# Routing a token to its expert inside the loop of the second attention, with fixed regions per expert

## The chip, the cores and the metric

The kernel runs on one core of a Trainium2 chip. The metric is the device time in microseconds (us) of one execution; the median of three runs of the kernel before is 1037.84 us (1036.01 to 1039.11).

## The reference

The input is x of shape (32, 128, 128): 32 sequences of 128 tokens with 128 features, and a context of 32 x 120 tokens. Two layers follow each other, each a cross-attention and a feed-forward part:

```python
x = x + tanh(g_xattn[0]) * xattn0(layernorm(x), ctx, mask, bias)   # 16 heads of 8
x = x + tanh(g_ffn[0]) * ffn0(layernorm(x))                        # ternary weights, 128 -> 512 -> 128
x = x + tanh(g_xattn[1]) * xattn1(layernorm(x), ctx)               # 16 heads of 64
x = x + tanh(g_ffn[1]) * moe(layernorm(x))                         # 8 experts, top 1
```

The last part is what the change is about. For each of the 4096 tokens it computes 8 logits, picks the expert with the largest (the first one where several tie), and returns that expert's output times its softmax probability:

```python
logits = x_flat @ w_gate + b_gate
route_p, route_idx = max(softmax(logits)), argmax(softmax(logits))
h = relu(x_flat @ W1[e] + b1[e]);  y[e] = h @ W2[e] + b2[e]
out = y[route_idx] * route_p
```

## The kernel before

Everything is written out by engine: TensorE (PE), VectorE (DVE), ScalarE (ACT), GpSimd (POOL) and the DMA queue of SyncE (SP) each have their own list of instructions, and semaphores tie them together. B is 32 sequences, L is 128 rows, S is 120 context rows, E is 8 experts, and BLOCKS is 39 (32 + 8 - 1), the number of blocks of 128 rows that the experts work through at most. `staged`, `staged_quads` and `staged_slots` run a body with stages of several sequences interleaved (sequence `it` in the scores, `it - 1` in the probabilities, `it - 2` in the output), most of it in a hardware loop.

The stages in order of time: a preparation of weights; the first attention (`attn0`, sequence by sequence, its bias of 240 KB x 4 loaded for each); the first feed-forward part (`ffn0`); the second attention (`attn1`); the routing; the experts.

In the first attention SP's list sets the loads: `load_seq(it)` issues the context of `it + 1`, the mask, four parts of the bias, each once DVE has used the part before in its buffer, and then x of `it + 2` (line 313). Ahead of that loop SP issues one DMA (line 357) that writes `blank` rows to all 39 blocks of the DRAM buffer `sorted_rows` (39 x 128 rows of 258 floats).

In the second attention PE computes, for sequence `it`: scores (line 743), transposes of the probabilities of `it - 1` (762), projections of two coming sequences (767 to 769), the output product of `it - 2` into bank 7 (820), more transposes, the key projection, which writes bank 7 again once DVE has read the output there, the product with the values (797), the value projection, and transposes of sequence `it + 4` into bank 7 (855, 856). ACT copies those as `xcT_hi` (1088) and DVE takes the rest `xcT_lo` (1383). DVE normalises sequence `it + 4`, takes maxima and subtracts them (1346, 1349), sums (1189, 1194), adds the output of `it - 2` to x (1366) and takes its statistics (`bn_stats`, 1183). POOL scales the probabilities (515), four times a sequence.

Routing starts when the second attention has ended: DVE turns all statistics into scales (`scales`), normalises 32 sequences into `rec` (1397), PE transposes them (870) and multiplies by `w_gate` (877), DVE picks experts for all tokens, PE counts and ranks (883 to 890), DVE turns ranks into rows of `sorted_rows` (`place`, 1460), and POOL scatters `rec` there with 32 indirect DMAs (554), 128 rows of 1032 bytes each. Experts start at whole blocks, so no two of them share one. Then SP loads blocks (`load_rows`, lines 399 and 406), all after the last scatter has landed, and PE runs 39 blocks through their expert (902 to 920); POOL scatters each result to the output (569). The wait that separates the parts:

```python
at_least(sp, ex["xT_pe"], it - 3)
sp.wait_ge(ro["placed"], 16 * B)
sp.dma_start(rows_n[:, slot, :], sorted_blocks[bass.ds(it, 1), :, 0:D]...)
```

## Time and profile before

| what | value |
|---|---|
| median of three runs | 1037.84 us |
| the profiled execution's own time | 1036.23 us |
| its span, first to last instruction | 1034.5 us |
| PE busy in the span | 851.7 us (82%) |
| DVE busy | 719.7 us (70%) |
| ACT busy | 523.0 us (51%) |
| POOL busy | 437.5 us (42%) |
| mean granted clock of PE, of full speed | 0.931 |
| bytes moved by DMA | 66.44 MB |

The span is what the trace shows from the first to the last instruction; the execution's own time is 1.7 us more and covers what lies around it. Busy times are sums over the span and say little about one stage. PE's two records for one product of 32-bit floats are counted as two instructions; a transpose has one. The granted clock is 1.00 at 2.4 GHz and 0.50 at 1.2 GHz.

### The profile page before, as it was taken

Reading aid. Unit: us, or ns where it says so; the run is one execution under the profiler, and the core shown is the slowest. Engines: PE = TensorE matmul, PEld = TensorE weight load, DVE = VectorE, ACT = ScalarE, POOL = GpSimd, SP = SyncE. Lnnn points to the kernel's source line nnn. Section 1 sums busy time; section 2 is a strip of 40 time slices with the busy share of each in tenths; the row PEclk is TensorE's granted clock in tenths of the full one; section 3 lists DMA queues with packets and bytes.
Section 4 is the critical chain, followed back from the end, with each engine's and each line's share of the span. In section 5 each row is a group of like instructions: output and inputs, shape, how many; then the busy total and the mean of one; then the engine's idle time right before and its main releaser. Section 6 shows DMA issues by size and latency. Waiting matters only on the chain. (4 is left out here: it accounts for less than half of the span.)

```text
span 1034.5 us, 27527 instructions
## 1 busy us (share of the span) xinstructions
PE 851.7 (82%) x8550; PEld 677.9 (66%) x8551; DVE 719.7 (70%) x1700; ACT 523.0 (51%) x1088; POOL 437.5 (42%) x560
## 2 busy tenths in 40 slices
PE   0648888888887799699999999999999971079995
PEld 0425555555555477489999999999998871046663
DVE  3648999999997577488878778888887743034442
ACT  1325666666665455276666666666666520023331
POOL 2436666666677222333333333333333413724443
PEclk9869999999999799799999999999999965579998
DMA  5675555555554200000000000000000011222221
GB/s 167 199 164 127 136 136 136 136 136 136 136 139 146 66 0 0 6 11 6 7 7 5 5 5 7 5 5 5 5 2 1 16 68 46 102 65 70 68 67 28
DMA packets 111130, 66.44 MB, mean 64 GB/s; under 512 B 77401, under 2 KB 106844, under 8 KB 110960
## 3 DMA queue, kind: packets, MB, share of 16 engines
q1 hardware_dynamic: 107584, 59.55, 22.6%
q0 software_dynamic: 2784, 6.33, 1.7%
q8 instruction: 25, 0.41, 0.2%
q14 instruction: 17, 0.14, 0.0%
q10 hardware_dynamic: 720, 0.00, 0.0%
HBM read 54.38 MB, written 11.93 MB: 64 GB/s over the span
## 5 line engine op out<-in xcount | busy, mean ns | idle before, releaser
L515 POOL TENSOR_TENSOR b_t<-b_t,rden 128x480 f32<-128x480 f32 x128 | 125.1, 987 | 271.4 <-DVE rden L1194 271.4
L487 POOL TENSOR_TENSOR b_t<-b_t,mx 128x480 f32<-128x480 f32 x128 | 126.1, 986 | 89.5 <-DVE mx L1225 89.1
L964 ACT ACTIVATE b_t<-b_t 128x480 f32<-128x480 f32 x128 | 77.6, 606 | 81.0 <-POOL b_t L487 80.8
L1029 ACT COPY prT<-bank 120x512 f32<-120x512 f32 x128 | 69.0, 590 | 93.9 <-PE bank L762 93.9
L1349 DVE TENSOR_TENSOR b_t<-bank,mx 128x480 f32<-128x480 f32 x128 | 84.2, 658 | 12.8
L1222 DVE TENSOR_TENSOR b_t<-bank,w_t 128x480 f32<-128x480 f32 x128 | 83.5, 653 | 13.6 <-PE bank L618 13.3
L958 ACT COPY prT<-bank 120x512 f32<-120x512 f32 x128 | 71.2, 582 | 32.1 <-PE bank L629 32.0
L1225 DVE TENSOR_REDUCE mx<-b_t 128x4 f32<-128x480 f32 x128 | 83.6, 653 | 4.4
L1346 DVE TENSOR_REDUCE mx<-bank 128x4 f32<-128x480 f32 x128 | 83.1, 649 | 2.7 <-PE bank L743 2.7
L1189 DVE TENSOR_REDUCE den<-b_t 128x4 f32<-128x480 f32 x128 | 82.3, 643 | 2.6 <-ACT b_t L1035 0.5
L1477 DVE TENSOR_TENSOR work<-bank,b_t 128x512 f32<-128x512 f32 x39 | 27.0, 692 | 81.7 <-PE bank L902 81.7
L767 PE MATMUL bank<-xcT_hi,w_hi 128*128 128x256 f32 (+1 forms) x256 | 78.4, 306 | 3.1 <-ACT proj_t L1041 2.1
L1035 ACT ACTIVATE b_t<-b_t 128x480 f32<-128x480 f32 x128 | 78.6, 617 | 1.8 <-DVE b_t L1349 1.6
L629 PEld LDWEIGHTS bank<-ident,b_t 128*120 128x120 f32 x512 | 56.8, 140 | 24.2 <-ACT b_t L964 21.1
L768 PE MATMUL bank<-xcT_lo,w_hi 128*128 128x256 f32 (+1 forms) x256 | 72.2, 282 | 0.0
L769 PE MATMUL bank<-xcT_hi,w_lo 128*128 128x256 f32 (+1 forms) x256 | 71.8, 281 | 0.0
L629 PE MATMUL bank<-ident,b_t 128*120 128x128 f32 x512 | 69.0, 278 | 0.0
L762 PE MATMUL bank<-ident,b_t 128*120 128x128 f32 x512 | 68.2, 276 | 0.2 <-POOL b_t L515 0.2
L743 PE MATMUL bank<-k,proj_t 64*128 64x120 f32 x1024 | 65.6, 278 | 0.4 <-ACT k L1048 0.3
L797 PE MATMUL bank<-prT,work 120*64 120x128 f32 x1024 | 63.0, 276 | 2.2 <-ACT prT L1029 2.2
L743 PEld LDWEIGHTS bank<-k,proj_t 64*128 64x128 f32 x1024 | 59.7, 188 | 6.3 <-issue 6.3
L820 PE MATMUL bank<-wo,o1T 128*128 128x128 f32 x512 | 62.5, 275 | 0.8 <-DVE o1T L1377 0.8
(211 smaller groups left out, 2044.8 us busy)
## 6 DMA issues: line engine op xcount, KB each, us to landing
w_t<-in_fside_Bx16xSxS SPq DMA_DIRECT2D x128, 240.0 KB, 2.8
sorted_rows<-blank SPq DMA_DIRECT2D x1, 5031.0 KB, 21.9
ctx_tok<-in_ctx SPq DMA_DIRECT2D x64, 60.0 KB, 1.9
work<-sorted_rows SPq DMA_DIRECT2D x39, 65.0 KB, 1.8
work<-sorted_rows SPq DMA_DIRECT2D x39, 64.0 KB, 1.9
rec<-in_x SPq DMA_DIRECT2D x32, 64.0 KB, 2.3
w_t<-in_L_ffn_W SPq DMA_DIRECT2D x1, 2048.0 KB, 8.9
b_t<-in_L_ffn_b SPq DMA_DIRECT2D x1, 2048.0 KB, 7.0
```

The source lines that it names most:

```text
L487: pool.tensor_tensor(s, s, mx[:, par, HB * j:HB * j + HB].unsqueeze(2).to_broadcast([L, HB, S]), ALU.subtract).then_inc(a["shifted"], 1)
L515: pool.tensor_tensor(p, p, rden[:, par, HB * j:HB * j + HB].unsqueeze(2).to_broadcast([L, HB, S]), ALU.mult).then_inc(s["normed"], 1)
L629: mm = pe.transpose(bank[4 + j % 2][0:S, n * L:n * L + L], sc[:, npar, HB * j + n, :], ident[:])
L743: mm = pe.matmul(bank[2 * g + r][:, n * S:n * S + S], q1[rows, here, n_, par, :], k1[rows, here, n_, par, :], start=(n == 0), stop=(n == H ...
L767: pe.matmul(b_, hi_l, hi_r, start=first_, stop=False, skip_group_check=True)
L964: act.activation(p, p, ACT.Exp).then_inc(a["exp"], 1)
L1035: act.activation(p, p, ACT.Exp).then_inc(c["exp"], 1)
L1189: dve.reduce_sum(den[:, par, cols], sc[:, par, cols, :], AX_X).then_inc(s["den"], 1)
L1222: dve.tensor_tensor(s, bank[j][:, 0:HB * S].rearrange("p (h s) -> p h s", h=HB), bias_t[:, par, HB * j:HB * j + HB, :], ALU.add).then_inc( ...
L1225: dve.reduce_max(mx[:, par, HB * j:HB * j + HB], s, AX_X).then_inc(a["max"], 1)
L1346: dve.reduce_max(m, s, AX_X).then_inc(c["max"], 1)
L1349: dve.tensor_tensor(sc[:, par, HB * j:HB * j + HB, :], s, m.unsqueeze(2).to_broadcast([L, HB, S]), ALU.subtract).then_inc(c["shifted"], 1)
```

## The change

Each expert gets a region of 4096 + 128 rows of its own in `sorted_rows`, so the row of a token no longer depends on how many tokens the experts before it receive: it is the region's start plus the number of earlier tokens of the same expert. The loop of the second attention now also does, for `old = it - 2`: DVE adds the output into a buffer `stage` of four slots instead of into x, and takes `bn_stats` and `bn_aggr` at once; POOL makes scale and shift from them (`route_scale`, four operations on 128 x 1); ACT normalises; PE transposes into bank 7, ACT copies. For a pair of sequences, in the even iteration: two products with `w_gate` into bank 7 on PE, the addition of the bias and `pick_expert` (five small operations) on DVE, one exponential on ACT. In the odd one: three small bf16 products on PE that give the ranks, `own_place` (seven small operations) on DVE, `count_rows` and `place_rows` on POOL, the last with two indirect DMAs. The scatter of a slot has to land before DVE writes the slot again. The loop ends five iterations behind the last sequence instead of two.

After the loop: one product counts rows by expert, a chain of 14 small operations on one partition of DVE gives for each block its expert and its row (`block_e`, `block_row`), and SP writes 128 blank rows behind the last row of each expert (eight DMAs, each with its row from a register load). SP's load of a block takes its row from a register load too. The one large DMA of blank rows at the start becomes one of 128 rows. x has a tensor of its own, and the weights that lay in `rec` have theirs.

```diff
+def staged_quads(eng, n, body, ahead, behind):
+
+    first, last = -(-behind // 4), (n - ahead) // 4
+    for it in range(-ahead, 4 * first):
...
+    for it in range(4 * last, n + behind):
...
+    REGION = NT + 128
+    SPARE = E * REGION
...
-            sp.dma_start(sorted_rows.rearrange("(j p) c -> p j c", p=128),
-                         blank[:].unsqueeze(1).to_broadcast([128, BLOCKS, REC])).then_inc(blanked, 16)
+            sp.dma_start(sorted_rows[SPARE:SPARE + 128, :], blank[:]).then_inc(blanked, 16)
...
+            sp.wait_ge(ro["tails"], 1)
+            for e in range(E):
+                tail = sp.value_load(e_tail[0:1, e:e + 1], min_val=0, max_val=SPARE - 128)
+                sp.dma_start(sorted_rows[bass.ds(tail, 128), :], blank[:]).then_inc(blanked, 16)
+            for n in range(4):
+                sp.wait_ge(placed[n // 2][n % 2], 16 * (B // 4))
+            sp.wait_ge(ro["blocks"], 2)
+            sp.wait_ge(blanked, 16 * (E + 1))
...
+                    at = sp.value_load(block_row[0:1, bass.ds(it, 1)], min_val=0, max_val=SPARE)
                     at_least(sp, ex["xT_pe"], it - 3)
...
+                    sp.dma_start(rows_n[:, slot, :], sorted_rows[bass.ds(at, 128), 0:D]
...
+                    at = sp.value_load(block_row[0:1, bass.ds(late, 1)], min_val=0, max_val=SPARE)
                     at_least(sp, rows_out[late_slot], (use + (slot - 2) // 4) * 16)
...
+                pool.wait_ge(ro["stats"], 2 * k + 2)
...
+                pool.tensor_tensor(r, v[:, 1:2], powers[:, 2:3], ALU.add).then_inc(ro["rstd"], 1)
+                pool.tensor_tensor(m, zero[:], v[:, 0:1], ALU.subtract).then_inc(ro["rstd"], 1)
+                pool.wait_ge(ro["rstd"], 4 * k + 1)
+                pool.tensor_tensor(r, r, powers[:, 1:2], ALU.pow).then_inc(ro["rstd"], 1)
+                pool.wait_ge(ro["rstd"], 4 * k + 3)
+                pool.tensor_tensor(m, m, r, ALU.mult).then_inc(ro["rstd"], 1)
...
+            def place_rows(pair, use, pp):
...
+                        pool.wait_ge(placed[pp][n], use * 16)
...
+                pool.wait_ge(ro["xn"], pair * 2 + 2)
+                pool.wait_ge(ro["gate"], pair * 3 + 3)
+                pool.wait_ge(ro["place"], pair * 4 + 4)
+                pool.tensor_tensor(held[:], powers[:, 0:1], powers[:, 0:1], ALU.add).then_inc(ro["held"], 1)
+                for n in range(2):
+                    pool.indirect_dma_start(out=sorted_rows,
+                                            out_offset=bass.IndirectOffsetOnAxis(ap=place[:, pp, n:n + 1], axis=0),
...
-            pool.wait_ge(ro["place"], 1)
-            pool.wait_ge(ro["rec"], B + 1)
-            pool.wait_ge(blanked, 16)
-            for b in range(B):
...
-                                        in_=rec[:, b, :], in_offset=None, bounds_check=BLOCKS * 128 - 1, oob_is_err=False
-                                        ).then_inc(ro["placed"], 16)
+                par, old, pair = slot % 2, it - 2, turn * 2 + slot // 2 - 2
+                if live(it, B):
+                    scale_probs(it, par, 0, c)
+                if live(old, B):
+                    route_scale(old, par)
...
+                    scale_probs(it, par, 1, c)
+                if par == 1 and live(pair, B // 2):
+                    count_rows(pair, slot // 2)
+                    place_rows(pair, turn - 1, slot // 2)
+                if live(it, B):
+                    scale_probs(it, par, 2, c)
+                    scale_probs(it, par, 3, c)
...
+                if par == 0 and live(pair, B // 2):
+
+                    pe.wait_ge(ro["xT"], pair * 2 + 2)
...
+                    for n in range(2):
+                        mm = pe.matmul(bank[7][:, 128 + n * E:128 + n * E + E], r_rowT[:, n, :], w_gate_t[:],
+                                       start=(n == 0), stop=(n == 1), skip_group_check=True)
+                    mm.then_inc(ro["l_pe"], 1)
+                if par == 1 and live(pair, B // 2):
...
+                    pe.wait_ge(ro["pick"], pair * 5 + 5)
+                    at_least(pe, ro["seen"], pair * 2)
...
+                    pe.matmul(b_[:, 128:128 + 2 * E].rearrange("p (n e) -> p n e", n=2), before_bf[:], mine,
...
+                    pe.matmul(b_[:, 128:128 + 2 * E].rearrange("p (n e) -> p n e", n=2), ones_bf[:],
+                              were.unsqueeze(1).to_broadcast([L, 2, E]), start=False, stop=False, skip_group_check=True)
+                    pe.matmul(b_[:, 128 + E:128 + 2 * E], ones_bf[:], mine[:, 0, :],
+                              start=False, stop=True, skip_group_check=True).then_inc(ro["ranks_pe"], 1)
...
                         pe.wait_ge(c["x"], old + 1)
...
+                    if par == 0 and live(pair, B // 2):
+                        pe.wait_ge(ro["lg"], pair + 1)
+                    if par == 1 and live(pair, B // 2):
+                        pe.wait_ge(ro["place"], pair * 4 + 1)
                     project(1, bank[7], 0, L, S, c["k_pe"])
...
+                    pe.wait_ge(ro["xn"], old + 1)
+                    if live(first, B):
+                        pe.wait_ge(c["k"], 2 * it + 5)
...
+                    pe.transpose(bank[7][:, L + S:2 * L + S], stage[:, oslot, 0:D], ident[:]
+                                 ).then_inc(ro["xT_pe"], 1)
...
+            pe.wait_ge(ro["seen"], B)
+            pe.matmul(bank[0][:, 0:E], ones_bf[:], seen[:, 0, :], start=True, stop=True).then_inc(ro["count_pe"], 1)
...
+                    act.wait_ge(ro["rstd"], 4 * old + 4)
+                    act.activation(stage[:, oslot, 0:D], stage[:, oslot, D:2 * D], ACT.Identity,
+                                   bias=r_shift[:, par:par + 1], scale=r_rstd[:, par:par + 1]).then_inc(ro["xn"], 1)
...
+                if par == 0 and live(pair, B // 2):
+
+                    act.wait_ge(ro["pick"], pair * 5 + 2)
+                    act.activation(r_exp[:], r_below[:], ACT.Exp).then_inc(ro["exp"], 1)
+                if live(old, B):
+
+                    act.wait_ge(ro["xT_pe"], old + 1)
+                    if live(far, B):
+                        act.wait_ge(c["xcT_pe"], far + 1)
+                    act.copy(r_rowT[:, par, :], bank[7][:, L + S:2 * L + S]).then_inc(ro["xT"], 1)
...
+                at_least(dve, ro["exp"], pair)
+                dve.tensor_tensor(r_below[:], r_lg[:], r_best[:].unsqueeze(2).to_broadcast([L, 2, E]), ALU.subtract
+                                  ).then_inc(ro["pick"], 1)
...
+                dve.scalar_tensor_tensor(out=r_key[:], in0=r_below[:], scalar=0.0,
...
+                dve.reduce_max(r_top[:], r_key[:], AX_X).then_inc(ro["pick"], 1)
...
+                at_least(dve, ro["ranks_pe"], pair - 1)
+                at_least(dve, ro["seen"], pair * 2 - 2)
+                dve.tensor_tensor(onehot[:, pp, :, :], r_key[:], r_top[:].unsqueeze(2).to_broadcast([L, 2, E]), ALU.is_equal
...
+                dve.wait_ge(ro["ranks_pe"], pair + 1)
+                dve.tensor_tensor(r_at[:], bank[7][:, 128:128 + 2 * E].rearrange("l (n e) -> l n e", n=2),
+                                  region[:].unsqueeze(1).to_broadcast([L, 2, E]), ALU.add).then_inc(ro["place"], 1)
+                dve.wait_ge(ro["exp"], pair + 1)
+                dve.reduce_sum(r_sum[:], r_exp[:], AX_X).then_inc(ro["gate"], 1)
+                dve.wait_ge(ro["place"], pair * 4 + 1)
+                dve.tensor_tensor(r_own[:], r_at[:], onehot[:, pp, :, :], ALU.mult).then_inc(ro["place"], 1)
...
+                dve.reduce_sum(r_pos[:], r_own[:], AX_X).then_inc(ro["place"], 1)
...
+                for n in range(2):
+                    at_least(dve, placed[pp][n], use * 16)
...
+                                  ).then_inc(ro["gate"], 1)
+                dve.wait_ge(ro["place"], pair * 4 + 3)
+                dve.tensor_copy(place[:, pp, :], r_pos[:]).then_inc(ro["place"], 1)
+
             def attn1(it, turn, slot):
...
                     dve.wait_ge(c["y_pe"], old + 1)
-                    dve.tensor_tensor(seq_rows(old), bank[7][:, 0:D], seq_rows(old), ALU.add).then_inc(c["x"], 1)
+                    if par == 0:
+                        at_least(dve, ro["l_pe"], pair + 1)
+                    else:
+                        at_least(dve, ro["ranks_pe"], pair + 1)
+                    at_least(dve, placed[oslot // 2][oslot % 2], (turn + (slot - 2) // 4) * 16)
+                    dve.tensor_tensor(stage[:, oslot, D:2 * D], bank[7][:, 0:D], seq_rows(old), ALU.add).then_inc(c["x"], 1)
+                    dve.wait_ge(c["x"], old + 1)
+                    dve.memset(settle[:], 0.0)
+                    dve.bn_stats(r_stats[:], stage[:, oslot, D:2 * D]).then_inc(ro["stats"], 1)
+                if par == 0 and live(pair, B // 2):
+
+                    dve.wait_ge(ro["l_pe"], pair + 1)
+                    dve.tensor_tensor(r_lg[:], bank[7][:, 128:128 + 2 * E].rearrange("l (n e) -> l n e", n=2),
+                                      bg_bc[:].unsqueeze(1).to_broadcast([L, 2, E]), ALU.add).then_inc(ro["lg"], 1)
+                if live(old, B):
+                    dve.wait_ge(ro["stats"], 2 * old + 1)
+                    at_least(dve, ro["rstd"], 4 * old - 4)
+                    dve.memset(settle[:], 0.0)
+                    dve.bn_aggr(r_mv[:, par, :], r_stats[:]).then_inc(ro["stats"], 1)
+                if par == 0 and live(pair, B // 2):
+                    pick_expert(pair, here)
+                if par == 1 and live(pair, B // 2):
+                    own_place(pair, turn - 1, here)
...
-                if live(old, B):
-                    stats_of(old, c)
```

How the order changes is shown at two places. First DVE, in the loop of the second attention, around the addition of the output of `it - 2`; `mx` and `den` are the maxima and the sums of the scores. Before:

```order
L1366 ISA
L1366 TENSOR_TENSOR rec<-bank,rec 128x128
L1345 REGISTER_ALU
L1346 TENSOR_REDUCE mx<-bank 128x4
L37 REGISTER_ALU
L1349 TENSOR_TENSOR b_t<-bank,mx 128x480
L1189 TENSOR_REDUCE den<-b_t 128x4
L1194 RECIPROCAL rden<-den 128x4
L1189 TENSOR_REDUCE den<-b_t 128x4
L1194 RECIPROCAL rden<-den 128x4
L1183 ISA
```

In the change, in an odd iteration:

```order
L1301 RECIPROCAL rden<-den 128x4
L1528 ISA
L1528 TENSOR_TENSOR stage<-bank,xs 128x128
L1530 MEMSET settle 128x1
L1531 BN_STATS r_stats<-stage 128x6
L1538 REGISTER_ALU
L36 REGISTER_ALU
L1540 MEMSET settle 128x1
L1541 BN_AGGR r_mv<-r_stats 128x2
L1476 TENSOR_TENSOR r_at<-bank,region 128x16
L1479 TENSOR_REDUCE r_sum<-r_exp 128x2
L1480 ISA
```

Between the addition and the next maximum there were no operations; now there are eleven in an odd iteration (ten in an even one), and the `BN_STATS` has moved up from behind the sums. The addition of the bias or of `region` to what PE left in bank 7 is among them.

Second PE, same loop, behind the output product (`wo`). Before:

```order
L820 MATMUL bank<-wo,o1T 128x128 x8
L751 REGISTER_ALU
L762 MATMUL bank<-ident,b_t 120x128 x8
L827 REGISTER_ALU
L767 MATMUL bank<-xcT_hi,w_hi 128x256
L768 MATMUL bank<-xcT_lo,w_hi 128x256
L769 MATMUL bank<-xcT_hi,w_lo 128x256
```

In the change, in an odd iteration:

```order
L900 MATMUL bank<-wo,o1T 128x128 x8
L913 ISA
L918 MATMUL bank<-onehot,before_bf 128x16
L920 MATMUL bank<-seen,ones_bf 128x16
L922 MATMUL bank<-onehot,ones_bf 128x8
L830 REGISTER_ALU
L841 MATMUL bank<-ident,b_t 120x128 x8
L929 REGISTER_ALU
L846 MATMUL bank<-xcT_hi,w_hi 128x256
L847 MATMUL bank<-xcT_lo,w_hi 128x256
L848 MATMUL bank<-xcT_hi,w_lo 128x256
```

Three bf16 products (two with `w_gate` in an even iteration) stand between the output product and the transposes of the probabilities; one transpose of `stage` is added behind the value projections.

## Rows read from the trace of the kernel before

**Rows 1.** Windows: us, busy PE PEld DVE ACT POOL, PEclk, DMA share, GB/s
```profile
605.50:617.62 12.12, 12.12 (x133) 11.20 (x131) 9.78 (x21) 8.05 (x18) 3.90 (x5) 1.00 0.02 5
```

**Rows 2.** Chain of waits, 906 to 911 us: start, us, what
```profile
906.37 2.56 DMA sorted_rows<-rec,place
910.92 0.46 PE bank L907
```

**Rows 3.** Timeline of DVE, 38 to 73 us
```profile
38.98 0.66 DVE L1222 TENSOR_TENSOR b_t<-bank,w_t 128x480 f32<-128x480 f32 x1 [2.14 <-PE bank L618]
47.48 0.66 DVE L1222 TENSOR_TENSOR b_t<-bank,w_t 128x480 f32<-128x480 f32 x1 [1.95 <-PE bank L618]
62.92 0.29 DVE L1198 BATCH_NORM_STATS2 stats<-rec 128x6 f32<-128x128 f32 x1 [14.10 <-DMA rec<-in_x]
72.40 0.66 DVE L1222 TENSOR_TENSOR b_t<-bank,w_t 128x480 f32<-128x480 f32 x1 [2.40 <-PE bank L618]
```

**Rows 4.** DMA issues of the page; timeline of SP, 37 to 59 us
```profile
sorted_rows<-blank SPq DMA_DIRECT2D x1, 5031.0 KB, 21.9
37.88 12.37 SPq L319 DMA_DIRECT2D ctx_tok<-in_ctx  x1
58.57 0.62 SPq L313 DMA_DIRECT2D rec<-in_x  x1
```

**Rows 5.** Timeline of the second attention's loop, DVE, PE and ACT
```profile
613.87 0.29 DVE L1366 TENSOR_TENSOR rec<-bank,rec 128x128 f32 x1
614.71 0.28 PE L767 MATMUL bank<-xcT_hi,w_hi 128*128 128x240 f32 x1
618.16 0.69 DVE L1377 COPY o1T<-bank 128x512 f32<-128x512 f32 x1 [0.70 <-PE bank L797]
620.22 0.37 ACT L1088 CAST xcT_hi<-bank 128x248 fp32r<-128x248 f32 x1
620.62 0.42 DVE L1383 TENSOR_TENSOR xcT_lo<-bank,xcT_hi 128x248 fp32r<-128x248 f32 x1 [1.00 <-ACT xcT_hi L1088]
```

**Rows 6.** Timeline of PE: eight transposes in the loop, eight router products after it
```profile
625.24 1.04 PE L762 MATMUL bank<-ident,b_t 128*120 128x128 f32 x8
842.76 1.71 PE L877 MATMUL bank<-w_gate_t,proj_t 128*128 128x8 f32 x8
```

**Rows 7.** Timeline of DVE and POOL: small operations, and one beside POOL's scaling
```profile
832.45 0.16 DVE L1147 SCALAR_TENSOR_TENSOR tmp_all<-tmp_all 128x6 f32<-128x6 f32 x1
812.51 1.01 DVE L1144 TENSOR_TENSOR tmp_all<-stats_all 128x26 f32<-128x26 f32 x1
812.47 0.99 POOL L515 TENSOR_TENSOR b_t<-b_t,rden 128x480 f32<-128x480 f32 x1 [0.36 <-DVE rden L1194]
```

**Rows 8.** Groups of instructions on POOL
```profile
L569 POOL DMA_INDIRECT out_x<-work x39 | 38.7, 992 | 21.6 <-POOL idle L568 16.8 <-issue 4.8
L554 POOL DMA_INDIRECT sorted_rows<-rec,place x32 | 31.4, 980 | 41.6 <-DVE place L1460 32.1 <-issue 9.5
L460 POOL TENSOR_TENSOR rstd<-rstd,powers 128x1 f32<-128x1 f32 x32 | 17.4, 545 | 2.5
```

**Rows 9.** Timeline of the last sequences, PE and DVE
```profile
823.65 0.99 POOL L515 TENSOR_TENSOR b_t<-b_t,rden 128x480 f32<-128x480 f32 x1 [0.36 <-DVE rden L1194]
824.75 1.04 PE L762 MATMUL bank<-ident,b_t 128*120 128x128 f32 x8
831.36 0.29 DVE L1366 TENSOR_TENSOR rec<-bank,rec 128x128 f32<-128x128 f32 x1 [2.14 <-PE bank L820]
```

**Rows 10.** Source line L899, register loads; timeline of SP and PE
```profile
L899 PEldq TENSOR_LOAD <-block_e x39: 297/302/491, 910.9 to 1016.5; - x39
908.96 1.31 SPq L399 DMA_DIRECT2D work<-sorted_rows  x3
974.85 0.33 SPq L399 DMA_DIRECT2D work<-sorted_rows  x1
979.72 0.27 PE L907 MATMUL bank<-ident,work 128*128 128x128 f32 x1
```

331 lines of the change are left out of this document (171 added, 160 removed).

## The prediction

> **What bounds the kernel now.** I read the windows first, to see which engine fills each stage, then the chain of waits that ended last, then the timelines of three places: the start of the first attention, one period of the second attention's loop, and the way from the last sequence to the first expert block.
>
> In the second attention one sequence takes 12.12 us, and PE is busy for all of it at full clock; DVE is busy for 9.78 of it, POOL for 3.90 [rows 1]. So work added to PE lengthens this stage, and work on DVE does so only when its slack is gone. Behind this loop nothing overlaps: the last addition of an output starts at 831.36 [rows 9] and the first expert's transpose at 910.92 [rows 2], 79.6 us later. Most of that is 32 scatters, one behind the other on POOL, at 0.98 us and 0.30 idle each, 1.28 in all [rows 8]; the last needs 2.56 us to land [rows 2]. The experts take the rest, 1034.5 - 910.9 = 123.6 us.
>
> In the first attention there is a hole that has to do with routing too. DVE stands 14.10 us for x of the fifth sequence [rows 3]. SP had issued the blank rows, 5031 KB that need 21.9 us to land, and its next issue took 12.37 us, so that x went out at 58.57 only [rows 4]. The first additions of the bias for three sequences start at 38.98, 47.48 and 72.40: 8.50 us apart, then 24.92 [rows 3], an excess of 16.4. I count 2.3 of it for PE at half clock after the hole.
>
> **Term 1, the blank rows.** 5031 KB become 129 KB (1 block of 39). Without them x of the fifth sequence goes out behind that pass's bias loads, which wait for DVE's fourth addition; DVE came to the wait at 62.92 - 14.10 = 48.82, so a wait of 0 to some 3 us can stay. I take 15 us back, between 12 and 16.4. The new tables and sets on POOL at the start are short and lie beside the preparation of the weights.
>
> **Term 2, the loop.** On PE: one more transpose per sequence. Eight take 1.04 us in the loop, so 0.13. Two router products per pair: eight records (four products of two passes) took 1.71 at half clock, 0.43 each, so 0.21 at full clock and 0.43 per pair [rows 6]. Three bf16 products per pair: no row at this size; between nothing and the same 0.21 each, and as they have one pass I take 0.08 each, 0.25 per pair. That is 0.13 + (0.43 + 0.25)/2 = 0.47 us per sequence, and PE has no room for it.
>
> Besides PE there is a ring through bank 7. The key projection writes the bank at 614.71; ACT reaches `xcT_hi` at 620.22, 5.51 later; DVE starts `xcT_lo` at 620.62, 0.40 later. In the period before that was 608.50, and the addition started at 613.87, 5.37 later, and took 0.29 [rows 5]. With 0.05 to reach PE the ring is 11.62, so it has 0.50 us to spare in 12.12. The change puts into it: on ACT a 128 x 128 copy ahead of `xcT_hi` (0.2, as `xcT_hi` itself is 0.37 for 248 columns), on DVE more waits ahead of the addition (0.1), a memset (0.1), `bn_stats` (0.29, the addition's size) and one small addition that frees the bank, which I take at 0.2: a small operation is 0.16 [rows 7] plus 0.03 to the next that depends on it. That gives 12.5 going into an even iteration, less than PE's own 12.12 + 0.13 + 0.43 = 12.68. Going into an odd one come the exponential on ACT (0.2) and the second memset and `bn_aggr` (0.35): 13.05, against PE's 12.12 + 0.13 + 0.25 = 12.50. The larger of each, 12.68 and 13.05, make 12.87 on average, +0.75 us per sequence. Sequences 0 to 2 have nothing to route, 29 have: 22 us. The ends are 0.47 x 29 = 14 (PE alone) and 1.5 x 29 = 44 (below, second rival).
>
> DVE gets 1.5 to 2 us per sequence (ten operations in even, eleven in odd iterations, one of them moved, at 0.1 to 0.25). It now waits 0.70 for the product with the values and 1.00 for `xcT_hi` [rows 5]; with the period 0.75 longer it has 2.45 us of room. This is hidden, but with nothing left over.
>
> POOL gets per sequence `route_scale`: 0.55 for the power [rows 8] and three operations of about 0.2, and per pair two scatters (2.56) and four small operations, some 3 us per sequence on top of 3.90. The probabilities 2 and 3 of an odd iteration leave POOL 3.4 us later; PE wants them in the next period, so it costs nothing in the loop. At the end it does: PE's transposes of the last sequence start at 824.75, behind POOL's scaling of 823.65 [rows 9], with nothing else to do. I add 3 us.
>
> **Term 3, from the last addition to the first expert.** Counted from the addition of sequence 31: statistics 1.0; `route_scale` on POOL 1.1; normalising on ACT 0.4; transpose, copy and router products with PE at half clock 1.7; six DVE operations 1.3; ranks 0.7; four dependent operations of `own_place` 1.1, so 7.3 us. Then two scatters and the landing, 0.3 + 1.28 + 2.56, to 11.5. Beside it the count: PE, then DVE's 14 operations on one partition, to about 11.6. The longest way is SP's: the ends of the regions are known at 7.6, then eight times a register load and an issue. A register load took PE 0.302 us, and three issues in a row 1.31, 0.44 each [rows 10]; with 0.2 for the register arithmetic that is 0.95 each and 7.6 in all, landed 2 us later at 17; one more load and a block's own 2 us make 19.4. 79.6 - 19.4 = 60.2 us back; 53 to 64, as I have no row for SP's register loads.
>
> By the Trainium skill (DMA: Bandwidth & Descriptors, section Latency and other measured facts) a `tensor_load` has a floor of some 600 ns; the trace's 302 ns on PE is half of it. By the page, nine of them would add 2.7 us and the gain would be 57.5.
>
> **Term 4, the experts.** SP has two register loads per block more, 0.5 us each. A block's load is issued at 974.85 and PE's transpose that wants it comes after the one at 979.72, so some 3 us of room cover them [rows 10]. Nothing.
>
> **The sum** is 1034.5 - 15 + 22 + 3 - 60 = 984.5 us of span, 986.2 with the 1.7 around it. The profiled execution is 1.6 below the median of the three runs; against the median it is 988.
>
> **The rivals.**
> *The port between DVE and POOL.* A DVE addition of two tensors in SBUF, 26 columns wide, took 1.01 us where small ones take 0.16; POOL's scaling had begun 0.04 before it and ended 0.06 before it [rows 7]. It looks held by POOL. A pair has four such operations (`r_below`, `r_key`, `onehot`, `r_own`), and they come just when POOL scales or does `route_scale`. Each up to 0.85 longer is 1.7 per sequence; DVE then needs 9.78 + 1.8 + 1.7 and gaps, some 13.6, +1.5 x 29 = 44 us in place of 22: 1010. Against it: POOL's piece is mostly over when they come.
> *PE alone decides.* The ring is shorter than I made it: 14 in place of 22, 980.
> *The hole stays.* x is late for another reason, such as the bias loads ahead of it: 15 us more, 1003.
> *Scatters starve in the loop.* POOL's scatters took 992 ns beside a working DVE and 980 beside an idle one [rows 8], so a slowdown has little behind it. If each took 2.5 us more, a pair's last scaling would come 1 us after PE wants it, 14 us in all: 1002. By the Trainium skill (SBUF — State Buffer, section A bandwidth-pool intuition) an indirect DMA's descriptors wait while DVE holds the shared port, 620 ns becoming 3100 ns.
> *Slower than before.* The DVE addition into a slot of `stage` waits for the scatter that emptied it, issued one iteration earlier. From addition through `own_place`, sums, POOL's scaling and first scatter to the landing I count 2.2 + 2.1 + 1.0 + 0.9 + 2.56 = 8.8 us of 12.9, so 4 spare. Beyond that, all three engines stand once a pair. With 14 pairs the 50 us are lost if a landing takes 4 + 3.6 = 7.6 us longer than 2.56, about 10. At 11 us the time is 988 + 14 x 4.5 = 1051. The only landing above that in the rows is the 21.9 us of 5031 KB.
>
> **How the numbers follow.** Forecast 0.47, the port 0.20, PE alone 0.16, the hole stays 0.08, starved scatters 0.06, slower 0.03. The likeliest is 988. Its own bounds (loop 14 to 30, blank rows 12 to 16.4, routing 53 to 64) give 975 to 1002; the port rival reaches 1010, and I take 974 to 1011, which leaves out slower and the far side of the port. A difference of 0.3% is what a measurement of this kernel can tell from none; faster by more than that 0.96, within 0.01, slower 0.03.
>
> **What would show it.** Right: no wait for x of the fifth sequence; a period of 12.7 to 13.0 us in the loop, with short waits of PE ahead of the key projection in odd iterations only; some 19 us from the last addition to the first expert, the eight blank writes in the chain; experts at 123 to 124 us. Wrong: DVE with no wait left in the period, small two-input operations near 1 us, DVE waiting on a scatter, or PE waiting for rows in the experts.

## The result, and the profile after

| what | before | after |
|---|---|---|
| median of the runs | 1038.2 us | 988.85 us (985.08 to 990.14) |
| the profiled execution's own time | 1036.23 us | 990.14 us |
| its span | 1034.5 us | 988.4 us |
| PE / DVE / ACT / POOL busy | 851.7 / 719.7 / 523.0 / 437.5 us | 852.4 / 736.9 / 539.0 / 478.3 us |
| mean granted clock of PE | 0.931 | 0.958 |

The ratio is 0.952, with a 95% interval of 0.949 to 0.955. The two spans differ by 46.1 us, and four points of time divide that: the first and the last addition of an output in the second attention, the addition of sequence 28, behind which the stage runs out, and the first transpose of an expert.

| piece | before | after | difference | predicted |
|---|---|---|---|---|
| to the first addition | 468.34 | 453.43 | -14.9 | -15 |
| from there to the addition of sequence 28 | 339.40 | 357.96 | +18.6 | +22 |
| from there to the last addition | 23.62 | 31.75 | +8.1 | +3 |
| from there to the first expert | 79.56 | 20.65 | -58.9 | -60 |
| the experts | 123.6 | 124.6 | +1.0 | 0 |
| sum | | | -46.1 | -50 |

The start, in the timeline of DVE, is the place of [rows 3] (columns: start, us, engine, line, operation; in brackets the idle time ahead of it and what ended it):

```profile
48.06 0.28 DVE L1305 BATCH_NORM_STATS2 stats<-xs 128x6 f32<-128x128 f32 x1
...
55.42 0.66 DVE L1329 TENSOR_TENSOR b_t<-bank,w_t 128x480 f32<-128x480 f32 x1 [0.70 <-PE bank L696]
```

The statistics of the fifth sequence start at 48.06 with no wait for x, where [rows 3] has 14.10, and the third sequence's first bias addition starts at 55.42 in place of 72.40.

The loop, in an odd iteration, DVE and then PE:

```profile
620.36 0.29 DVE L1528 TENSOR_TENSOR stage<-bank,xs 128x128 f32<-128x128 f32 x1
620.70 0.29 DVE L1531 BATCH_NORM_STATS2 r_stats<-stage 128x6 f32<-128x128 f32 x1
...
621.24 0.14 DVE L1476 TENSOR_TENSOR r_at<-bank,region 128x16 f32<-128x16 f32 x1
...
622.07 0.66 DVE L1503 TENSOR_REDUCE mx<-bank 128x4 f32<-128x480 f32 x1
```

```profile
619.36 0.17 PE L918 MATMUL bank<-onehot,before_bf 128*128 128x16 bf16 x1
619.39 0.17 PE L920 MATMUL bank<-seen,ones_bf 128*128 128x16 bf16 x1
619.42 0.17 PE L922 MATMUL bank<-onehot,ones_bf 128*128 128x8 bf16 x1
619.44 1.07 PE L841 MATMUL bank<-ident,b_t 128*120 128x128 f32 x8
...
620.95 0.28 PE L848 MATMUL bank<-xcT_hi,w_lo 128*128 128x256 f32 x1
621.44 0.38 PE L846 MATMUL bank<-xcT_hi,w_hi 128*128 128x240 f32 x1 [0.21 <-DVE r_at L1476]
```

Read the starts, not the durations: the three bf16 products hold PE for 0.08 us together. The key projection (L846) starts 0.49 behind the product ahead of it, where 0.12 is usual, and what it waited for is DVE's small addition `r_at`. This is the ring through bank 7 of the prediction. The bracket says 0.21, but the time lost is 0.37: ends on PE are modelled. The waits of the stretch from 607 to 762 us show the same thing twice, and the weight loads (PEld) give the whole of it:

```profile
PEld bank L846 <- DVE r_at L1476: 2.5, 6, 0.4
PE bank L846 <- DVE r_at L1476: 1.2, 6, 0.2
PEld bank L846 <- DVE r_lg L1535: 1.2, 3, 0.4
```

Odd iterations wait each time, even ones (`r_lg`) every second time. At the entry of the hardware loop is something the prediction did not have; DVE, POOL and PE:

```profile
523.38 2.51 DVE L1284 TENSOR_SCALAR xn<-xs,mean_all,scale_all 128x128 f32 x1
```
```profile
522.86 0.97 POOL L613 DMA_INDIRECT sorted_rows<-stage,place  x1 [0.30 <-issue]
523.85 1.94 POOL L555 TENSOR_TENSOR b_t<-b_t,rden 128x480 f32<-128x480 f32 x2
```
```profile
531.62 0.38 PE L846 MATMUL bank<-xcT_hi,w_hi 128*128 128x240 f32 x1 [2.05 <-DVE r_lg L1535]
```

DVE's normalisation took 2.51 us instead of 0.34 and ended at 525.89, 0.10 behind POOL's scalings; PE paid 2.05. The scalings cannot be the whole of it: they began 0.47 behind the normalisation, whose usual 0.34 would have been over. What stood beside it from its start was POOL's second scatter instruction, with the scalings following at once. So the scatter held it first, as far as the traces tell, and the scalings after that: in scatter_twice (below), where no scaling follows the scatter, it took 0.52 there and ended 0.06 behind the scatter instruction. Not every overlap holds: in the loop it started 0.09 us behind the start of a scatter (577.10, 577.01) and took 0.35. From the addition ahead of this place to the one behind it, which I call the step at the entry, 15.23 us went by where 12.7 are usual.

The end of the attention, answering to [rows 9], POOL, DVE, PE:

```profile
826.49 0.99 POOL L555 TENSOR_TENSOR b_t<-b_t,rden 128x480 f32<-128x480 f32 x1 [1.57 <-DVE rden L1301]
...
828.88 1.08 POOL L613 DMA_INDIRECT sorted_rows<-stage,place  x1 [0.55 <-issue]
830.27 0.98 POOL L613 DMA_INDIRECT sorted_rows<-stage,place  x1 [0.30 <-issue]
831.25 1.95 POOL L555 TENSOR_TENSOR b_t<-b_t,rden 128x480 f32<-128x480 f32 x2
```
```profile
831.86 0.29 DVE L1528 TENSOR_TENSOR stage<-bank,xs 128x128 f32<-128x128 f32 x1 [3.34 <-DMA sorted_rows<-stage,place]
```
```profile
832.32 0.66 PE L841 MATMUL bank<-ident,b_t 128*120 128x128 f32 x4 [1.80 <-POOL b_t L555]
...
834.58 3.68 PE L876 MATMUL bank<-prT,work 120*64 120x128 f32 x32 [0.68 <-ACT prT L1128]
```

POOL's counting and scattering, 3.8 us, stand ahead of the last two scalings of sequence 31; PE waits 1.80 for them, and then runs at half clock: the product with the values takes 3.68 us where it took 1.97 in the loop. DVE waits 3.34 for a scatter to land; the chain of waits that ended last does not go through that wait here, but through POOL's scatters and scalings.

The way to the first expert, in the chain of waits (start, us, what; the eight pairs of load and issue are alike):

```profile
850.11 0.49 SPq L419
850.63 0.18 SPq L419
851.10 0.39 SPq L420
...
858.86 2.08 DMA sorted_rows<-blank
861.02 0.29 SPq L430
861.35 0.15 SPq L430
861.76 1.89 DMA work<-sorted_rows
863.65 0.14 issue
863.79 0.46 PE bank L1003
```

The eight writes of blank rows are on the path, as forecast: 8.75 us from the known ends of the regions to the last issue.

### The profile page after: what moved, and what is told of

It reads as the page before. It is cut to its first block, busy times and chain, and to the rows that moved or that the text cites. A ratio compares the mean times of both kernels' runs of the same rounds, so it can differ in the third digit from the quotient of the medians.

```text
span 988.4 us, 28737 instructions
## 1 busy us (share of the span) xinstructions
PE 852.4 (86%) x8588; PEld 675.6 (68%) x8589; DVE 736.9 (75%) x1938; ACT 539.0 (55%) x1159; POOL 478.3 (48%) x753
## 4 chain that ended last, share of the span: by engine, by line
PE 46%; issue 22%; POOL 13%; DVE 12%; DMA 2%; ACT 2%; SPq 2%; DVEq 1%; POOLq 1%; ACTq 0%
PE bank L876 6%; PE bank L846 5%; POOL b_t L527 4%; PE bank L998 4%; PE bank L848 4%; PE bank L847 4%; PE bank L1009 3%; DVE mx L1503 3%; PE bank L822 3%; PE bank L841 3%; PE bank L781 3%; PE bank L900 3%; PE bank L790 2%; POOL rstd L500 2%; DVE b_t L1506 1%
## 5 line engine op out<-in xcount | busy, mean ns | idle before, releaser
L846 PE MATMUL bank<-xcT_hi,w_hi 128*128 128x256 f32 (+1 forms) x256 | 80.0, 313 | 8.1 <-DVE r_lg L1535 2.9
```

The source lines that it names most:

```text
L846: pe.matmul(b_, hi_l, hi_r, start=first_, stop=False, skip_group_check=True)
```

## The experiments

**The blank rows alone.** The kernel before, with one edit:

```diff
-            sp.wait_ge(ro["tables"], 2)
-            sp.dma_start(sorted_rows.rearrange("(j p) c -> p j c", p=128), ...)
...
             load_seq(B - 1, 1)
+            sp.wait_ge(a["biased"], NB * B)
+            sp.wait_ge(ro["tables"], 2)
+            sp.dma_start(sorted_rows.rearrange("(j p) c -> p j c", p=128), ...)
```

> The kernel before, with its one DMA of 5031 KB of blank rows issued behind the last bias load instead of ahead of the loads of the fifth sequence. Theory (the 15 us at the start are the blank rows alone): no wait of DVE for x of the fifth sequence, the first addition of the second attention at 453.4 instead of 468.3, everything behind it unchanged, 1038.2 - 14.9 = 1023.3 us. Rival (the new tensors for x and the weights or the shorter set-up have a part in it): a gain of well under 14 us, with a wait left in the first four sequences.

1020.57 us against 1037.57 of before on the same chip, ratio 0.984 (0.982 to 0.986). The first addition of the second attention came at 451.85 us, 16.5 earlier; every piece behind it is as before (339.40, 23.61 and 79.54 us). So the term is the blank rows; the median fell by 17.0. Its size is known to some 2 us only: in the twelve traces of the changed kernel and its variants that addition lies between 449.07 and 453.43, 451.50 on average and so 16.8 earlier than in the one trace of before.

**The ring.** In the changed kernel, `bn_stats` goes behind the addition that frees the bank:

```diff
                     dve.tensor_tensor(stage[:, oslot, D:2 * D], bank[7][:, 0:D], seq_rows(old), ALU.add)...
-                    dve.wait_ge(c["x"], old + 1)
-                    dve.memset(settle[:], 0.0)
-                    dve.bn_stats(r_stats[:], stage[:, oslot, D:2 * D]).then_inc(ro["stats"], 1)
...
+                if par == 1 and live(pair, B // 2):
+                    first_place(pair)
                 if live(old, B):
+                    dve.wait_ge(c["x"], old + 1)
+                    dve.memset(settle[:], 0.0)
+                    dve.bn_stats(r_stats[:], stage[:, oslot, D:2 * D]).then_inc(ro["stats"], 1)
```

`first_place` is the first operation of `own_place`, the addition of `region`.

> The changed kernel, with bn_stats and its memset moved behind the small addition that frees bank 7 (the bias in even iterations, the region in odd ones). Theory (the ring through bank 7 ends last in the odd iterations): PE's wait ahead of the key projection, 0.62 us in four sequences, goes to nearly nothing, since the bank is free 0.35 us earlier; the four-sequence period falls from 51.36 to about 50.8, 0.15 us per sequence, 4.5 us in all: 984 us. Rival (PE's own work alone sets the period, and the waits are an artefact of how ends are modelled): the period stays 51.36 and the time 988.9.

980.64 us, ratio 0.945 (0.943 to 0.947), and 351.23 us from the first addition to that of sequence 28, where the changed kernel has 357.96 and 359.64 in its two profiled executions. Four sequences took 50.10 us in place of 51.36, 0.31 less for each and not 0.15: I had gone by PE's busy time (50.74 of 51.36), which hides half of each wait; the PEld lines above had the right number. No wait of PE for DVE is left in the loop but the one at its entry (2.04 us), so what remains over 48.66 us of before, 0.36 us a sequence, is PE's own work.

**Doubling PE's part.**

```diff
+                    for _ in range(2):
                         for n in range(2):
                             mm = pe.matmul(bank[7][:, 128 + n * E:128 + n * E + E], r_rowT[:, n, :], w_gate_t[:], ...)
```

> The changed kernel with the two router products of each pair computed twice, 0.37 us more for PE in every even iteration (the records of one set start 606.76, the next operation 607.10). Theory (the ring ends last in all odd iterations and one even iteration in two, where PE waits 0.4 us for the small addition of DVE): one of two added pieces vanishes in that wait, four sequences take 51.36 + 0.37 = 51.7 to 51.8 us, 2.5 to 3 us in all: 991.7. Rival (PE alone sets the period): both count, 52.1, 5.4 us in all: 994. Second rival (the ring alone): 51.36 as before, 989.

Four sequences took 51.82 us and the whole 992.71 (ratio 0.959, 0.956 to 0.962): of the two added pieces of 0.37, 0.74 in all, 0.46 came through, so that most of one was swallowed by a wait. The loop after is bound by both, by the ring in three iterations of four.

**DVE's normalisation later.**

```diff
-                if live(far, B):
+                if live(far, B) and not live(old, B):
                     normalise_all(far, par, c, "xcT_pe")
...
                     own_place(pair, turn - 1, here)
+                if live(far, B) and live(old, B):
+                    normalise_all(far, par, c, "xcT_pe")
```

> The changed kernel, with DVE's normalisation of sequence it + 4 moved from the start of an iteration to behind pick_expert or own_place. Theory (at the entry of the hardware loop this operation, 0.34 us elsewhere, took 2.51 us and ended 0.1 us behind POOL's two scalings: the two engines share a way to SBUF, and PE then waits 2.05 us): it no longer meets them, the step of 15.23 us becomes about 13; and as it also leaves the ring through bank 7, PE's waits in the loop go as in stats_behind, four sequences in 50.1 us instead of 51.36: 989 - 2 - 8 = 979 us. Rival (the 2.51 us are the loading of the loop's code, which meets whatever operation stands there): the step stays above 15 and only the 8 us of the ring come: 981. Second rival (behind pick_expert it meets POOL's route_scale or second scaling, and PE's transposes wait for it): four sequences at 51.4 us or more, no gain.

978.26 us, ratio 0.943 (0.940 to 0.945). The step at the entry of the loop fell from 15.23 to 12.63 us, and the normalisation took 0.34 or 0.35 each time there and in the loop. The loading of code as a cause falls, since the step did not stay. Four sequences took 50.38.

**POOL's room in the loop.**

```diff
                                             oob_is_err=False).then_inc(placed[pp][n], 16)
+                    pool.indirect_dma_start(out=sorted_copy, ..., in_=stage[:, 2 * pp + n, :], ...
+                                            oob_is_err=False).then_inc(placed[pp][n], 16)
```

(All waits on `placed` count 32 a use.)

> The changed kernel, with each scatter of the loop issued a second time, into a second DRAM buffer that nobody reads; POOL is occupied 2.8 us longer per pair and the second copy has to land too. Theory (POOL's room in the loop is some 1.2 us a pair, from the end of its last scaling at 605.88 to PE's transposes at 607.10): those scalings end 2.8 us later, PE waits 1.0 to 1.6 us a pair, 14 to 22 us over 14 pairs and 3 at the end: 1005 to 1013 us. Rival (POOL has room for it): only the end, 992. Second rival (the landing comes too late for DVE's addition into the slot): DVE waits on a scatter in the loop, over 1015.

1002.91 us, ratio 0.967 (0.965 to 0.969); four sequences took 52.82 us, 0.73 a pair more, less than I gave it. The waits from 600 to 700 us name POOL:

```profile
PEld bank L846 <- POOL b_t L556: 3.6, 8, 0.5
```

Two scalings a pair are late by 0.5 us each. So 2.8 us more of POOL cost 0.73: the slack is some 2 us a pair, and no DVE wait for a landing is seen in the loop. The rest of the loss against the changed kernel lies behind the loop: 35.55 us from the addition of sequence 28 to the last one and 23.35 from there to the first expert.

This run also shows the rival of the port at work in the loop, DVE and then POOL:

```profile
604.21 0.63 DVE L1464 TENSOR_TENSOR r_below<-r_lg,r_best 128x16 f32<-128x16 f32 x1
```
```profile
601.90 2.89 POOL L556 TENSOR_TENSOR b_t<-b_t,rden 128x480 f32<-128x480 f32 x3
```

With the late scalings running into the next one, `r_below` took 0.42 to 1.84 us in nine of 16 pairs, where it takes 0.17 to 0.24 in the loop of the changed kernel, and ended 0.04 or 0.05 behind POOL's scalings each time. No wait of PE for it is seen, but the room ahead of this rival was small. The step at the entry was 13.06 us here, since POOL's scalings began only 3.0 us behind the normalisation there, which took 0.52.

**POOL's order at the end.** In the changed kernel, only for sequence 31:

```diff
+                end = isinstance(it, int) and it == B - 1
+                if end:
+                    scale_probs(it, par, 2, c)
+                    scale_probs(it, par, 3, c)
                 if par == 1 and live(pair, B // 2):
                     count_rows(pair, slot // 2)
                     place_rows(pair, turn - 1, slot // 2)
-                if live(it, B):
+                if live(it, B) and not end:
```

> The changed kernel, with the scatters of the last odd iteration of sequence 31 issued behind POOL's two last scalings instead of ahead of them; the loop is as it was. Theory (the 8 us lost at the end of the attention are POOL's 3.8 us of counting and scattering ahead of those scalings, and the half clock that PE falls to while it waits): PE's transposes of sequence 31 no longer wait 1.80 us, the products behind them may stay at full clock (1.9 us in place of 3.7, twice), and the last addition comes 2 us (clock still falls) to 6 us earlier than 843.14: 983 to 987 us. Rival (DVE's wait of 3.34 us for a free slot of stage is what costs): that wait grows by 2 us, since the scatter goes later, and the last addition comes no earlier or later than 843.14.

993.08 us, ratio 0.957 (0.955 to 0.959): slower than the changed kernel (985.08 to 990.14, all four of this run above 992), and the rival was right, though the wait of DVE grew by 6.5 us and not by 2. From the addition of sequence 28 to the last one took 34.16 us. DVE, SP's issue of b1, and the chain:

```profile
839.60 0.29 DVE L1532 TENSOR_TENSOR stage<-bank,xs 128x128 f32<-128x128 f32 x1 [9.81 <-DMA sorted_rows<-stage,place]
```
```profile
832.77 0.37 SPq L414 DMA_DIRECT2D b_t<-in_L_ffn_b  x1
```
```profile
832.27 7.21 DMA sorted_rows<-stage,place
```

A scatter that lands 2.8 us after its start in the loop took 7.21 here: 0.5 us behind it SP had issued the 2048 KB of `b1`, which took 8.3 us themselves. The later traces agree: in own_slots, place_last and combined that load goes out 0.46 to 0.48 us behind a scatter's start, and the scatters of that pair take 7.3 to 7.9 us; in the changed kernel it goes out 5 us behind, and they take 2.6 to 2.9. No run moved the load itself, so it is the likely cause and not a shown one. The work on PE was indeed on time (the product with the values took 1.97 us), and then PE stood for DVE.

**Slots of their own.** The same with two more slots of `stage`, for sequences 30 and 31:

```diff
+        def own(slot, k):
+            return slot + 2 if isinstance(k, int) and k >= B - 2 else slot
...
-                    at_least(dve, placed[oslot // 2][oslot % 2], (turn + (slot - 2) // 4) * 16)
+                    if oslot < 4:
+                        at_least(dve, placed[oslot // 2][oslot % 2], (turn + (slot - 2) // 4) * 16)
```

> place_end (the scatters of the last odd iteration of sequence 31 behind POOL's last scalings), and the outputs of sequences 30 and 31 go to two slots of stage of their own, so that no addition at the end waits for a scatter to land. Theory (in place_end the DVE addition of sequence 30 waited for a scatter that took 7.2 us to land, beside the 2048 KB of b1; that wait is the loss, and the half clock of PE behind it its echo): no wait of DVE for a landing, the products with the values and the output product of sequence 31 at or near full clock, and from the addition of sequence 28 to the last one about 26 us in place of 31.75 in the changed kernel and 34.16 in place_end: 983 us. Rival (PE falls to half clock there for want of work whatever the slots do, and POOL's order is indifferent): 30 to 32 us and 987 to 989.

982.95 us, ratio 0.948 (0.946 to 0.950), and 26.82 us from the addition of sequence 28 to the last one. PE stays at full clock:

```profile
830.25 1.97 PE L887 MATMUL bank<-prT,work 120*64 120x128 f32 x32 [0.73 <-ACT prT L1139]
833.18 0.33 PE L976 MATMUL bank<-ident,stage 128*128 128x128 f32 x1 [0.96 <-ACT stage L1188]
834.12 2.02 PE L911 MATMUL bank<-wo,o1T 128*128 128x128 f32 x16 [0.61 <-ACT r_rowT L1209]
```

So behind POOL's order there was a second lock, the slot, and opening the first alone made it worse. The slots alone, with POOL's order as it was, were not tried.

**POOL's order everywhere.** The same swap in every odd iteration, without the slots:

```diff
-                if par == 1 and live(pair, B // 2):
-                    count_rows(pair, slot // 2)
-                    place_rows(pair, turn - 1, slot // 2)
                 if live(it, B):
                     scale_probs(it, par, 2, c)
                     scale_probs(it, par, 3, c)
+                if par == 1 and live(pair, B // 2):
+                    count_rows(pair, slot // 2)
+                    place_rows(pair, turn - 1, slot // 2)
```

> The changed kernel, with counting and both scatters behind POOL's last two scalings in every odd iteration. The scalings then run from about 601.1 to 603.0 on the clock of the changed kernel's trace, beside DVE's normalisation at 602.5, and the first scatter starts at about 604.5. Theory of the shared way (an operation of DVE from SBUF to SBUF is held until POOL's scaling ends): the normalisation takes 0.8 to 1 us instead of 0.34 once a pair, in the ring, 14 x 0.5 = 7 us, and the end as in place_end, 4 us: about 1000. Theory of the landing (the mechanism of the rival on the slower side): 2.8 us from issue to landing put it at 607.3, 0.4 ahead of DVE's addition at 607.71, so no wait in the loop; if a wait for a scatter is seen there, each us of it costs 14. If neither bites: 993.

987.89 us, ratio 0.953 (0.951 to 0.955), and the forecast of 1000 was wrong: I had put the scalings where the normalisation is, and they come earlier. The normalisation took 0.34 or 0.35 each time, at the entry of the loop too, whose step fell to 13.05 us; the period stayed (51.36 us for four). The first scatter of a pair started at 598.93 and DVE's addition into its slot at 602.91, so with 2.8 us of landing 1.2 are left. The end cost 34.89 us, as in place_end.

**Blank rows from two queues.**

```diff
-            for e in range(E):
+            for e in range(E // 2):
                 tail = sp.value_load(e_tail[0:1, e:e + 1], min_val=0, max_val=SPARE - 128)
...
+            act.wait_ge(ro["tails"], 1)
+            for e in range(E // 2, E):
+                tail = act.value_load(e_tail[0:1, e:e + 1], min_val=0, max_val=SPARE - 128)
+                act.dma_start(sorted_rows[bass.ds(tail, 128), :], blank[:]).then_inc(blanked, 16)
```

> The changed kernel, with the blank rows behind experts 4 to 7 written from ScalarE's queue and only those behind 0 to 3 from SP's. Theory (SP's eight register loads and issues, 1.10 us each, are the longest way to the first expert): four of them go, 4.4 us; the last lands at about 856.6 and the first expert starts 16.3 us behind the last addition instead of 20.65: 984.5 us. Rival (the landing of the last scatter or the count of blocks holds the loads anyway): the scatters are issued until 853.5 and land 2.9 us after their start, at 855.2, so less than 4.4 only if a landing takes over 4 us; then some 18 us and 986.

986.49 us, ratio 0.950 (0.948 to 0.953), and 18.30 us from the last addition to the first expert: 2.35 won, not 4.4. The landings of SP's writes, the answer on their source line, first in the changed kernel (all eight on SP), then here (the four that SP kept):

```profile
DMA to landing us min/median/max: 2.0/2.2/2.8
```
```profile
DMA to landing us min/median/max: 3.2/4.0/4.5
```

Issued twice as fast, each takes 2 us longer to land, and the chain of waits ends with such a landing (4.25 us). Where in the DMA engines they wait was not tried.

**The changed kernel again, and the edits together.**

> The changed kernel once more, unaltered, beside the combinations on the same chip: 985 to 990 us, the step at the entry of the loop 15.2, the one behind it 12.5 or 14.1 (by whether PE falls to half clock after its wait of 2.05 us), and the end 30 to 32 us.

986.9 us (984.63 to 990.03), ratio 0.954 (0.952 to 0.957). Here the step behind the entry took 14.16 us and the end 28.15; the profiled execution above had 12.48 and 31.75. The end misses my 30 to 32. Both vary with whether PE falls to half clock after a wait. At the end the waits are the same as in the changed kernel's first trace, but the clock stayed:

```profile
831.07 0.65 PE L841 MATMUL bank<-ident,b_t 128*120 128x128 f32 x4 [1.80 <-POOL b_t L555]
833.33 1.97 PE L876 MATMUL bank<-prT,work 120*64 120x128 f32 x32 [0.68 <-ACT prT L1128]
836.12 2.03 PE L900 MATMUL bank<-wo,o1T 128*128 128x128 f32 x16 [0.56 <-DVE o1T L1554]
```

Behind the entry it is the other way round: after a wait of 2.06 us here and 2.05 there, the product with the values took 3.61 us here and 1.97 there. The two spans differ by 5.4 us: 2.9 lie ahead of the first addition, 3.6 at the end and 0.6 in the experts, less 1.7 in the loop.

`combined` is the changed kernel with the edits of the ring, of POOL's order everywhere, of the slots and of the two queues; `combined_xn` has the later normalisation too.

> The changed kernel with four edits together: bn_stats behind the addition that frees bank 7, counting and scatters behind POOL's last scalings in every odd iteration, slots of their own for sequences 30 and 31, and the blank rows written from two queues. If the terms add up: four sequences in 50.1 us (8 us less in the loop), no hold of 2.5 us at its entry (2 to 3.6), 26.8 us instead of 31.75 at the end (5), 18.3 instead of 20.65 behind it (2.4): 988.9 - 17.4 to 19 = 970 to 971.5 us. Rival (with the shorter period the first scatter, issued later than in the changed kernel, lands behind DVE's addition into its slot, 1.2 us of room in place_last): DVE waits on a scatter in the loop and some of the 8 us are given back, 974 or more.

971.38 us (970.92 to 973.27), ratio 0.939 (0.937 to 0.941): the terms add up. Four sequences (windows: us, busy PE, PEld, DVE, ACT, POOL, PEclk, DMA share, GB/s) and the pieces:

```profile
600.75:650.86 50.11, 50.11 (x532) 46.35 (x533) 43.13 (x123) 34.70 (x74) 25.28 (x44) 1.00 0.05 15
```

50.11 us for four, 12.76 for the step at the entry, 26.85 at the end, 18.64 behind it. No wait for a scatter is seen in the loop. It is 6% faster than before and 1.6% faster than the changed kernel on the same chip.

> combined, with DVE's normalisation behind pick_expert or own_place too. Theory (PE's own work alone sets the period once the ring is short enough, 12.52 us a sequence): nothing more to win, 970 to 971.5 us, four sequences in 50.1. Rival (an iteration of xn_later took 50.38 us for four, so the late normalisation has a price of its own): 0.07 us a sequence, 2 us more, 972 to 973.

973.05 us, ratio 0.940 (0.938 to 0.942): the same 50.1 us for four and nothing won. Its loop is 0.5 us longer from the first addition to that of sequence 28. The medians differ by 1.7 us, but the runs overlap (972.35 to 973.33 here, 970.92 to 973.27 in combined), so no price of the late normalisation is shown.

## Why the prediction held, point by point

That 988 met 988.85 so closely is in part luck. The terms were each near, but in the profiled execution the loop cost 3.4 us less than forecast (with the entry in it) and the end 5.1 more, and the span was 988.4 for a forecast of 984.5. In after_again the pieces are -17.8, +20.2, +4.5, -58.8 and +0.4 us, -51.5 in all for a forecast of -50. One sum was wrong: the bounds of the three terms (8 us in the loop, 3 in the blank rows, 7 in the routing above the likeliest) give 1006 at the upper end and not 1002; the measured time is far from either.

- **Term 1** was 15, and is 14.9 in the profiled pair, 16.5 by itself. The cause is shown, the size to some 2 us.
- **Term 2** was 0.75 us a sequence and is 0.68 (51.36 - 48.66, by 4). The parts: PE's own 0.36 for 0.47, since the starts of the router pair are 0.37 apart and the bf16 products take 0.08, not 0.25; the ring 0.31 for 0.28, shown by stats_behind. My split by iterations was only half right: the waits come in odd iterations, but in every second even one too. DVE's additions were mis-sized, 1.0 us a sequence (43.20 busy in four after, 39.14 before) for 1.5 to 2. Its slack did not vanish: in the loop it still waits 0.67 to 1.16 us for `xcT_hi`. Not in the sum was the entry of the loop, a step of 15.23 where 12.7 is usual.
- **The 3 us at the end** were 8.1, the step that failed. POOL's delay was right as a mechanism and nearly as a size (PE waits 1.80 and 0.28). What I left out is what can follow: PE at half clock for its last two products, 3.68 and 3.76 us where the loop has 1.97 and 1.95, another 3.5. In after_again the waits are the same, the clock stays full and the end costs 4.5, so the half clock is worth 3.6.
- **Term 3** was 60.2 and is 58.9. The places are known at 7.0 us (7.3), the eight writes take 8.75 (7.6), their landing 2.08 (2.0), the load of the first block with its register and issue 2.85 (2.4). A register load took 0.27 us on SP, with 0.15 of register arithmetic behind it, and a whole turn 1.10. By the Trainium skill (DMA: Bandwidth & Descriptors, section Latency and other measured facts) a register load has a floor of about 0.6 us; the trace disagrees, as [rows 10] did for PE.
- **Term 4** was nothing and is 1.0 here, 0.4 in after_again (983.0 - 859.02 = 124.0); no wait for rows is seen there.
- **The port.** The rival's price was not paid in the loop of the changed kernel: `r_below` and `r_own` took 0.17 to 0.26 us beside one record of 0.45 at the end of the attention, which ended with POOL's scaling. The lock itself is real, as the entry of the loop and scatter_twice show, and the Trainium skill (GPSIMD Engine Reference, section 1, Specifications) names what it takes, DVE operations in a mode with two ports or with two inputs in SBUF. The small operations follow the reciprocal that starts a scaling by over 1 us, and so come just when it has ended: `r_below` at 608.76, the scaling until 608.68.
- **Slower than before.** The wait of DVE for a scatter's slot appeared, but at the end alone. In the loop the first scatter of a pair starts at 601.56, lands at about 604.4 and is wanted at 607.71, 3.3 us to spare where I had counted 4; place_end shows a landing of 7.21 us beside a large load.
- **Starved scatters** did not come: 1.08 and 0.97 us each in the loop, near the 0.98 of [rows 8], with DVE busy for 84% of it.

## What to carry to other kernels

Work that is spread into a loop costs there what its bound resource gives, so look for the ring beside the busiest engine, and put the operation that frees a shared buffer ahead of the ones that only use its result: here that is 7 to 8 us for one operation moved. Price the last iterations of a pipeline by themselves: waits that the loop hides come out there, several at once, and a PE that has waited may do its next products at half clock: after the same wait of 1.80 us it did in one execution (3.68 us) and not in another (1.97). Put the spread between executions beside each term before reading it to a tenth. When two waits lock one place, an edit that opens only one can be slower; look at what waits next before dropping it.

## What the runs showed of the hardware

- DVE's normalisation, SBUF to SBUF, 128 x 128, took 2.51 us instead of 0.34 when it started 0.52 us into a scatter instruction of POOL that two scalings followed, and 2.81 (in stats_behind) when it started 0.21 into it, and ended 0.10 and 0.09 behind the scalings; beside one scaling in the loop of stats_behind and of combined it took 0.45 to 0.48 and ended 0.07 or 0.08 behind it; `r_below`, two inputs of 128 x 16 in SBUF, took up to 1.84 us in scatter_twice in place of 0.17 and ended 0.04 or 0.05 behind POOL's scalings; `bn_stats` at 608.05 took its 0.29 us in the middle of a scaling (607.69 to 608.68).
- An indirect scatter of 129 KB landed 2.8 us after its start in the loop and 7.2 to 7.9 in four traces (place_end, own_slots, place_last, combined) in which a load of 2048 KB went out 0.5 us behind it on another queue.
- Eight writes of 129 KB from one queue, 1.10 us apart, landed in 2.2 us each; from two queues at that pace each, SP's took 4.0 (median). The two scatters beside them took 3.9 and 5.1, and 2.8 and 2.9 beside the writes of one queue.
- After a wait of 2.05 us at the entry of the loop and of 1.80 us at its end, PE's next long product ran at full clock in one execution (1.97 us) and at half clock in another (3.61 and 3.68), with the same kernel.
